# State-space stages: B and C rows by way of DRAM and broadcast loads, with deeper rings

## What was changed

The three bf16 parts, the picks, their PSUM banks and the copies of ScalarE go. TensorE projects 32 rows (16 of B, 16 of C), ScalarE copies them to SBUF in fp32, one DMA stores them to DRAM, and one DMA per row reads it back into all 128 partitions. The B rows have a ring of 4 in SBUF, the C rows and h one of 8. The exponentials get four PSUM banks in place of two. The softplus and its parts for the next sequence move about one state forward, and the input step u moves from after state 14 to before state 13 on GpSimd; the sum's lag on TensorE grows from 3 to 4 states. The tap diagonals share memory with hc.

```diff
-    RING = 4
-    LAG = RING - 1
-    AHEAD = 3
+    RING = 8
+    AHEAD = 4
+    SUMS = 4
+    LAG = 4
...
-        bsb = m.sb("bsb", [P, T])
+        bsb = m.sb("bsb", [P, AHEAD, T])
...
-        bank_b, bank_c = m.bank("bank_b"), m.bank("bank_c")
-        bank_d = [m.bank("bank_d0"), m.bank("bank_d1")]
+        bank_d = [[m.bank(f"bank_d{r}{c}") for c in range(HALVES)] for r in range(2)]
...
+            def store_rows(it, par):
+                sp.wait_ge(rows_ready.sem, rows_ready.at(it, 1))
+                sp.nop(nofuse=True)
+                sp.dma_start(rows_dram[par], rows[:, :]).then_inc(rows_stored.sem, 16)
+
+            def load_b(it, par, n):
+
+                if shared(n):
+                    if dBp_ready.positive(it, 2 * (n // SHARED)):
+                        sp.wait_ge(dBp_ready.sem, dBp_ready.at(it, 2 * (n // SHARED)))
+                        sp.nop(nofuse=True)
+                elif dBx_ready.positive(it, 2 * own_index(n - AHEAD) + 2):
+                    sp.wait_ge(dBx_ready.sem, dBx_ready.at(it, 2 * own_index(n - AHEAD) + 2))
+                    sp.nop(nofuse=True)
+                sp.dma_start(bsb[:, n % AHEAD, :], rows_dram[par, n, :].partition_broadcast(P))\
+                  .then_inc(b_loaded[n % AHEAD].sem, 16)
+
+            def load_c(it, par, n):
+
+                if hc_ready.positive(it, 2 * (n - RING) + 2):
+                    sp.wait_ge(hc_ready.sem, hc_ready.at(it, 2 * (n - RING) + 2))
+                    sp.nop(nofuse=True)
+                sp.dma_start(csb[:, n % RING, :], rows_dram[par, NSTATE + n, :].partition_broadcast(P))\
+                  .then_inc(c_loaded[n % RING].sem, 16)
+
+            def body(it, q, n0):
+                par = n0 % 2
+                sp.wait_ge(rows_stored.sem, rows_stored.at(it, 16))
+                sp.nop(nofuse=True)
+                for n in range(NSTATE):
+                    load_b(it, par, n)
+                    load_c(it, par, n)
+                    if n0 < LAST and n == 12:
+                        store_rows(it + 1, 1 - par)
...
             def body(it, q, n0):   # TensorE
-                pe.wait_ge(bc_ready.sem, bc_ready.at(it, 1))
                 for n in range(NSTATE):
-                    ... (picks of B[n] and C[n] into bank_b and bank_c)
+                    if more and n == LAG:
+                        project_z(it + 1, q + 1)
                     if n >= LAG:
                         accumulate(it, n - LAG)
...
-                            project_z(it + 1, q + 1)
-                        if n == 6:
                             project_bc(it + 1, 1 - par)
+                            project_dlt(it + 1, 1 - par)
                         if n == 7:
-                            project_dlt(it + 1, 1 - par)
-                        if n == 8:
                             project_dt(it + 1)
...
-                        if h_ready.positive(it, 2 * n - 1 + c):
-                            act.wait_ge(h_ready.sem, h_ready.at(it, 2 * n - 1 + c))
-                        act.activation(bank_d[c][:, :], delta[:, par, c, :], ACT.Exp,
+                        if h_ready.positive(it, 2 * (n - 2) + c + 1):
+                            act.wait_ge(h_ready.sem, h_ready.at(it, 2 * (n - 2) + c + 1))
+                        act.activation(bank_d[n % 2][c][:, :], delta[:, par, c, :], ACT.Exp,
                                        scale=decay[:, c, n:n + 1]).then_inc(dA_ready.sem, 1)
-                    act.activation(csb[:, n % RING, :], bank_c[:, :], ACT.Copy).then_inc(c_copied.sem, 1)
...
-                        if n == 5:
+                        if n == 4:
                             silu(it + 1, 1 - par, n0 + 1)
                         if n == 6:
-                            first_part(it + 1)
-                        if n == 7:
+                            copy_rows(it + 1)
                             copy_dlt(it + 1)
-                            second_part(it + 1)
+                        if n == 8:
+                            magnitude(it + 1, 0)
                         if n == 9:
-                            magnitude(it + 1, 0)
+                            magnitude(it + 1, 1)
...
-                            ve.wait_ge(b_ready.sem, b_ready.at(it, o + 1))
+                            ve.wait_ge(*row_loaded(b_loaded, it, n))
...
-                            ve.tensor_tensor(dBx[:, o % 2, c, :], u[:, par, c, :], bank_b[:, :],
+                            ve.tensor_tensor(dBx[:, o % 2, c, :], u[:, par, c, :], bsb[:, n % AHEAD, :],
                                              ALU.mult).then_inc(dBx_ready.sem, 1)
+                    if n0 >= 1 and n == LAG:
+                        skip_sum(it - 1, 1 - par)
...
                         # GpSimd
+                    if n == 13 and n0 < LAST:
+                        input_step(it + 1, 1 - par)
                     for c in range(HALVES):
-                        pool.wait_ge(c_copied.sem, c_copied.at(it, copy_index(n) + 1))
+                        pool.wait_ge(*row_loaded(c_loaded, it, n))
...
+                        if n == 11:
+                            step_size(it + 1, 1 - par, 0)
                         if n == 12:
-                            step_size(it + 1, 1 - par, 0)
-                        if n == 13:
                             step_size(it + 1, 1 - par, 1)
-                        if n == 14:
-                            input_step(it + 1, 1 - par)
```

More of the change, by code:

```diff
@@ L51, in counter, with state_space_phase @@
         return Counter(self.ctx, self.nc, self.prefix + name, per)
-def state_space_phase(nc, prefix, signals, turn, xT, x_dram, const, w):
+def state_space_phase(nc, prefix, signals, turn, xT, x_dram, const, w, rows_dram):
     NSTATE = 16
@@ L59, in state_space_phase @@
     R = w["w_dt"].shape[0]
-    BCR = 96
-    RING = 4
-    LAG = RING - 1
+    ROWS = 2 * NSTATE
+    RING = 8
+    AHEAD = 4
+    SUMS = 4
+    LAG = 4
     SHARED = 4
-    AHEAD = 3
     OWN = NSTATE - NSTATE // SHARED
-    COPIES = NSTATE + NSTATE // SHARED
     with ExitStack() as ctx:
@@ L70, in state_space_phase @@
         w_conv = m.sb("w_conv", [P, TAPS, HALVES, P])
[L71 to L74, removed]
+        w_bc = m.sb("w_bc", [P, HALVES, 3 * ROWS])
         w_dlt = m.sb("w_dlt", [P, HALVES, R])
@@ L83, in state_space_phase @@
         zs = m.sb("zs", [P, 2, HALVES, T])
-        part_a = m.sb("part_a", [BCR, T], BF16)
-        part_b = m.sb("part_b", [BCR, T], BF16)
-        bc = m.sb("bc", [BCR, 2, T], BF16)
+        rows = m.sb("rows", [ROWS, T])
         dlt = m.sb("dlt", [R, T])
@@ L99, in state_space_phase @@
         h = m.sb("h", [P, RING, HALVES, T])
-        hc = m.sb("hc", [P, RING, HALVES, T])
+        hc = m.sb("hc", [P, SUMS, HALVES, T])
         y = m.sb("y", [P, HALVES, T])
@@ L115, in state_space_phase @@
         a_ready = signals("a_ready")
-        diag_ready = signals("diag_ready")
         taps_ps = signals("taps_ps")
-        w_conv_ready = signals("w_conv_ready")
+        taps_ready = signals("taps_ready", 2)
         conv_ps = signals("conv_ps", 2)
@@ L124, in state_space_phase @@
         dlt_ps = signals("dlt_ps")
[L125 to L128, removed]
+        rows_ready = signals("rows_ready")
+        rows_stored = signals("rows_stored", 16)
         dlt_ready = signals("dlt_ready")
@@ L141, in state_space_phase @@
         u_ready = signals("u_ready", 2)
-        b_ready = signals("b_ready", OWN)
-        c_ready = signals("c_ready", COPIES)
-        c_copied = signals("c_copied", COPIES)
+        b_loaded = [signals(f"b_loaded{r}", 16 * NSTATE // AHEAD) for r in range(AHEAD)]
+        c_loaded = [signals(f"c_loaded{r}", 16 * NSTATE // RING) for r in range(RING)]
         dA_ready = signals("dA_ready", NSTATE * HALVES)
@@ L163, in state_space_phase, with diag @@
         block = ctx.enter_context(nc.Block())
-        N_LOADS = 9
+        N_LOADS = 7
         BASE = turn * SEQS
         LAST = SEQS - 1
+        def diag(c):
+            return hc[:, 0, c, :]
         def tokens(q, first=0, size=T):
@@ L171, in shared, with row_loaded @@
         def shared(n):
-            return n % SHARED == AHEAD
+            return n % SHARED == SHARED - 1
         def own_index(n):
             return n - n // SHARED
-        def copy_index(n):
-            return n + (n + AHEAD) // SHARED
+        def row_loaded(counters, it, n):
+            ring = len(counters)
+            return counters[n % ring].sem, counters[n % ring].at(it, 16 * (n // ring + 1))
         def passes(eng, body):
@@ L199, in _ @@
             sp.dma_start(w_dt[:, :], w["w_dt"]).then_inc(loaded.sem, 16)
-            sp.dma_start(part[:, :], w["part"]).then_inc(loaded.sem, 16)
             sp.dma_start(a_log[:, :, :], w["a_log"]).then_inc(loaded.sem, 16)
-            sp.dma_start(pick[:, :, :], w["pick"]).then_inc(loaded.sem, 16)
             sp.dma_start(w_out[:, :, :], w["w_out"]).then_inc(loaded.sem, 16)
@@ L206, in _ @@
             sp.wait_ge(loaded.sem, 16 * N_LOADS * (turn + 1))
```

(101 more changed lines are left out.)

## The program it belongs to

```python
xz = x @ W_in.T
xc, z = jnp.split(xz, 2, axis=-1)            # 256 inner channels each
xc = silu(depthwise_conv(xc, W_conv))        # 4 taps
dbc = xc @ W_xproj.T
dlt, Bm, Cm = dbc[..., :R], dbc[..., R:R + 16], dbc[..., R + 16:]
delta = jax.nn.softplus(dlt @ W_dt.T + b_dt)
deltaA = jnp.exp(delta[..., None] * A)                       # 16 states
deltaBx = delta[..., None] * Bm[:, :, None, :] * xc[..., None]
def step(h, inp):
    dA, dBx, c = inp
    h = dA * h + dBx
    return (h, jnp.einsum('bdn,bn->bd', h, c))
...
y = (ys + xc * D) * silu(z)
return y @ W_out.T
```

## The kernel as it stood

| quantity | value |
|---|---|
| median of 3 runs | 5616.74 us (5608.3 to 5619.32) |
| the profiled execution, its own time | 5614.01 us |
| its span | 5612.1 us |
| mean granted clock of TensorE | 0.966 of full speed |
| busy in 400 to 500 us (state space) | PE 77.63, DVE 77.40, POOL 81.17, ACT 62.42 us |
| busy in 900 to 1000 us (attention) | PE 96.01, DVE 80.24, POOL 78.78, ACT 68.71 us |
| moved by DMA, whole kernel | 401.74 MB |
| moved by DMA in 400 to 500 us | 0 GB/s |

### Its profile

The page is one execution under the profiler, slowest core; times in us unless marked ns, Lnnn a source line. Parts: engine busy times, 40 slices in busy tenths (PEclk is TensorE's granted clock), DMA queues, the critical chain, the costliest instruction groups (busy, mean ns, idle before and its releaser), DMA issues. The chain is left out here.

```text
span 5612.1 us, 115070 instructions
## 1 busy us (share of the span) xinstructions
PE 5032.5 (90%) x35572; PEld 2620.9 (47%) x35572; DVE 4228.8 (75%) x7371; ACT 3587.7 (64%) x6073; POOL 3942.2 (70%) x3460
## 2 busy tenths in 40 slices
PE   6777699999999999999999999999999966777798
PEld 2323255555555555555555555555555522332243
DVE  5777577877787778777878787878787835777666
ACT  5666467677766776777667766776677645666333
POOL 5777677777777777777777777777777715877400
PEclk8999899999999999999999999999999978999899
DMA  0000233334333443334333443334333300000000
GB/s 25 1 1 0 64 97 98 96 99 111 99 96 95 109 105 96 95 98 112 101 95 97 109 106 95 97 97 114 99 97 97 99 18 11 1 1 0 19 6 9
DMA packets 288616, 401.74 MB, mean 72 GB/s; under 512 B 99673, under 2 KB 107341, under 8 KB 288021
## 3 DMA queue, kind: packets, MB, share of 16 engines
q1 hardware_dynamic: 288468, 400.27, 28.3%
HBM read 24.72 MB, written 2.10 MB: 5 GB/s over the span
## 5 line engine op out<-in xcount | busy, mean ns | idle before, releaser
L1436 POOL TENSOR_TENSOR at_qn<-at_t,at_rn 128x512 f32<-128x512 f32 x768 | 961.4, 1273 | 575.9 <-ACT at_rn L1171 410.4
L1179 ACT ACTIVATE at_pr<-at_sc 128x384 f32<-128x384 f32 x768 | 396.3, 516 | 660.7 <-DVE at_sc L1306 660.2
L1302 DVE TENSOR_REDUCE at_mx<-at_bank_s 128x4 f32<-128x384 f32 x768 | 424.9, 553 | 510.8 <-PE at_bank_s L1006 509.4
L1006 PEld LDWEIGHTS at_bank_s<-at_qk 64*64 64x64 f32 x12288 | 530.7, 133 | 581.0 <-issue 581.0
L645 POOL TENSOR_TENSOR s_hc<-s_h,s_csb 128x512 f32<-128x512 f32 x512 | 637.0, 1268 | 234.1 <-DVE s_h L549 208.0
L1443 POOL TENSOR_TENSOR at_pr<-at_pr,at_rden 128x384 f32<-128x384 f32 x768 | 634.9, 827 | 219.4 <-DVE at_rden L1325 218.8
L1006 PE MATMUL at_bank_s<-at_qk 64*64 64x96 f32 x12288 | 676.0, 249 | 0.0
L262 PE MATMUL s_bank_y<-s_hc,ident 128*128 128x512 f32 x1024 | 543.6, 658 | 56.7 <-DVE s_y L507 56.7
L1417 POOL TENSOR_TENSOR at_sq<-at_sq 128x512 f32<-128x512 f32 x384 | 487.4, 1269 | 96.0 <-ACT at_sq L1161 96.0
L1016 PEld LDWEIGHTS at_bank_t<-ident,at_pr 128*96 128x96 f32 x3072 | 346.1, 126 | 405.1 <-issue 383.4
L1320 DVE TENSOR_REDUCE at_den<-at_pr 128x4 f32<-128x384 f32 x768 | 422.1, 550 | 142.9 <-ACT at_pr L1179 134.9
(11 more groups left out here) (189 smaller groups left out, 9703.4 us busy)
## 6 DMA issues: line engine op xcount, KB each, us to landing
at_qk<-at_qn SPq DMA_DIRECT2D x1536, 128.0 KB, 2.4
at_vals<-at_vtok SPq DMA_DIRECT2D x384, 192.0 KB, 2.5
at_vals<-at_vtok SPq DMA_DIRECT2D x384, 128.0 KB, 2.5
at_vals<-at_vtok SPq DMA_DIRECT2D x288, 64.0 KB, 2.1
at_xs<-xT SPq DMA_DIRECT2D x48, 128.0 KB, 2.3
at_w_qk<-in_at_w_qkv SPq DMA_DIRECT2D x96, 64.0 KB, 2.1
at_fs<-xT SPq DMA_DIRECT2D x48, 128.0 KB, 2.2
at_xs<-xT SPq DMA_DIRECT2D x48, 127.8 KB, 2.4
```

The source lines that it names most:

```text
L1006: mm = pe.matmul(bank_s[f][rows, i * KB:(i + 1) * KB], qk[rows, r, u, 0, LOOK + c:LOOK + c + QB], qk[rows, r, u, 1, c:c + KB], start=False ...
L1436: pool.tensor_tensor(qn[:, j, half, :], t[:, j, 2 * half, :], rn[:, :], ALU.mult)\
```

## On the chip

Change in run time: +1.7%.

The changed kernel took 5711.76 us (median of 4 runs, 5703.34 to 5716.99), the kernel before 5616.67 in the same session: 1.017 times as long, 95% interval 1.0152 to 1.0188. The forecast was 5433 us.

A forecast was written before the change was run, and what follows sets the result against it. GpSimd was to bound the stages: 59.8 us of multiplies plus 2.5 of bubbles make 62.3 us a sequence, a gain of 12.6; 7.5 gains twice, 189 us, less about 5, give 5433 us, range 5405 to 5495.

The forecast's parts named there:

- VectorE keeps 24 products of 0.678 us: Per state-space sequence, VectorE's input products keep their old duration; with 32 scans of 1.206 us they make 54.9 us.
- gain of 12.6 us: Middle of either state-space stage: one sequence falls from 74.92 to 62.3 us.
- milder: Way to slower: VectorE's product, both inputs in SBUF beside busy GpSimd, costs over 0.678 us; slower in all 0.04.
- backlog of two to four states: State-space stages: rings of eight for h and C keep GpSimd supplied over ACT table loads, silu block and skip sum.
- 2.5 us of bubbles: Idle time added per sequence for the step from one sequence to the next.
- GpSimd keeps 48 multiplies, 59.8 us: Per sequence: 32 by C, 8 shared inputs, 8 for step size, u and gate, at 1.245 us each.
- The waits for picks, 154.4 us: Whole kernel before: VectorE's waits for TensorE's pick of B, part of 222.1 us ahead of its 384 input products.
- the wait of 5.03 us: Kernel before, state-space row at 442.42: VectorE stands behind a pick of TensorE; GpSimd then idles 4.62 us.
- A load costs 1.04 us and fits: Per sequence, 32 loads of 256 KB at 252 KB a us take 33 us, under 60, four states ahead.
- the strongest way to slower: Rival: loads take 2.4 us without overlap, 77 us a sequence, kernel near 5670 us; slower in all 0.04.

## Looking back

### Why the prediction was wrong

The prediction said 5433 us, faster with a chance of 0.94; the kernel took 5711.76 us, 95 more than before. **The main cause: the change put B into SBUF, so VectorE's product u·B reads two SBUF operands while GpSimd, which is busy 82% of the middle of the stage, reads SBUF too, and the two hold each other up.** The product went from 678 to 1328 ns and GpSimd's multiply by C from 1268 to 1447 ns. With one input of the product taken from PSUM (the exponential in place of u) and every load left in place, the product took 669 ns and the changed kernel 5479.34 us, 232 less; with both inputs in SBUF and no load in the loop, the kernel before went to 5789.34 us, 173 more. In the changed kernel itself the same pair of products took 1.26 to 1.29 us where GpSimd stood (nearly) idle and 2.39 to 3.41 us where it ran. The Trainium skill, "SBUF — State Buffer", section "Who interferes with whom", states this rule for a VectorE instruction with two SBUF inputs beside a GpSimd one that reads SBUF; these runs agree, with the numbers above.

Point by point, each step of the prediction in short and then what became of it:

- **VectorE keeps 24 products of 0.678 us.** This is the step that failed. The duration was taken from a row whose second operand lay in PSUM and was carried to an operand in SBUF. It measured 1.328 us: 24 × 0.650 = 15.6 us more in each sequence, more than the whole gain of 12.6 us forecast for one. The prediction did name a dearer product, but as "milder" than slow loads, and gave it no price. Another row of the kernel before, the residual of a layer norm (`ln_res<-xT,x0T`, 128x512), has two SBUF inputs and takes 685 ns. It would not have warned: GpSimd does nothing in that stage (0.00 us busy in 4560 to 4630 us).
- **GpSimd is the bound, with a backlog of two to four states over the silu block and the skip sum, and 2.5 us of bubbles.** This step failed too, for want of following one order: the rings of eight hold h and C, but the ring of GpSimd's products hc kept its four slots. The lag of the sum grew from 3 to 4 states, and with it yz moved behind GpSimd's multiply of state 4. That multiply waits for a slot of hc, which TensorE frees by adding state 0. The change also put the z projection ahead of that sum (it stood behind state 5 before), and the z projection waits for the first half of ScalarE's silu block, whose second half waits for yz. Which of the two moves, the lag or the projection, weighs more was not tested. VectorE stood 10.69 us in the sequence shown, about 1.8 of them because the z projection ran at a granted clock of 0.50 and took 3.78 us, against 1.98 at 1.00 before; before the change, yz stood behind state 3, which needs no slot freed by the current sequence. With yz moved ahead of state 4 alone, the changed kernel took 5638.65 us, 73 less, and VectorE's waits for the exponential fell from 128.5 to 45.5 us.
- **GpSimd keeps 48 multiplies, 59.8 us, and a sequence takes 62.3 us.** With the two causes taken out together (one input of the product in PSUM, yz ahead of state 4) a sequence took 62.3 us and the kernel 5422.97 us, 10 below the forecast, with GpSimd busy 93% of the time. By these busy times GpSimd as the bound was right, under a condition that the change itself broke. That the length agrees to 0.1 us is partly luck: 93% of 62.3 us is 58.1 us of work and 4.2 of gaps, where 59.8 and 2.5 were forecast.
- **The waits for picks, 154.4 us, go.** They went: VectorE's waits ahead of its products fell from 222.1 to 13.7 us. But in the row read for it, the wait of 5.03 us, the pick itself took only 0.38 us. It came late because TensorE had sums and convolution matmuls ahead of it from 436.87 us on (the rows are below this list). So part of what was put down to the picks was TensorE's order, and the order of the engines is what then cost VectorE its 10.69 us.
- **A load costs 1.04 us and fits; the strongest way to slower is that it does not.** The loads took 3.6 to 4.4 us from issue to landing, longer than the 2.4 us read before from loads of half the size, but they overlapped, and neither VectorE nor GpSimd waited for one. With the fast product they ran at 131 GB/s at a DMA share of 0.47. The wrong rival was put first.

TensorE in the kernel before, ahead of VectorE's product at 442.42 us:

```profile
436.87 3.59 PE L262 MATMUL s_bank_y<-s_hc,ident 128*128 128x512 f32 x4 [4.15 <-DVE s_y L507]
440.29 1.87 PE L226 MATMUL s_bank_w<-xT,s_w_conv 128*128 x4
442.00 0.38 PE L292 MATMUL s_bank_b<-s_bc,s_pick 96*128 96x512 bf16 x1
```

The sum of one sequence closes, by the means of four in the middle of the first stage (211.24 to 511 us before, 212.8 to 543.9 us changed): 74.9 us before, − 14.6 for the waits ahead of the product (59.6 to 1.0 us in the four), − 1.4 for VectorE's two steps of the bf16 split, − 1.6 for smaller waits that went, + 16.1 for the product (679 to 1349 ns), + 9.0 for the scan's waits for the exponential (6.7 to 42.7) make 82.4 us, against 82.8 measured. So the change removed nearly 18 us a sequence from VectorE, and added 25.

The two causes overlap: taken out alone they gave 232 and 73 us, together 289 us. Why 17 us are in both was not traced.

### What to carry to other kernels

A duration read from a row belongs to its operands' places and to what the other engines do meanwhile: before moving an operand of VectorE from PSUM to SBUF, count its SBUF inputs and see whether GpSimd reads SBUF at the same time; if the count goes to two, price it at about twice (1.26 us a pair alone, 2.4 to 3.4 us beside GpSimd here). The move of the broadcast off TensorE gained only where one input of the product lay in PSUM: 5479.34 us, and 5422.97 with yz moved too. Both of those kernels left u out of the product, so they show what the move is worth and not a kernel to use; a layout with u or the row in PSUM was not tried, and the changed kernel's state-space stage already holds eight PSUM banks, all of them in use for exponentials, sums and projections. With yz moved alone, and the result intact, it took 5638.65 us, still 22 more than the kernel before. And when a lag or a ring changes by one, follow each instruction placed "at the lag" to the slot that the one before it waits for: here the place of yz, a step of 2.49 us, cost VectorE 6.66 us more of waiting in the sequence shown (10.69 against 4.03).

### What the runs showed that was not expected

- The slowdown is mutual but uneven: VectorE's 0.68 us product loses 0.65 us, GpSimd's 1.27 us multiply by C 0.18 us on average. Why it is uneven was not tested.
- 128 reads of one 2 KB DRAM row, spread to all partitions, held nothing up. With the fast product the DMA engines moved 131 GB/s at a share of 0.47, which is about 279 GB/s of busy time by division, not less than the 252 GB/s of the kernel before.
- TensorE got less work and a lower granted clock: over 150 to 550 us its busy time fell from 311.95 to 277.49 us and the clock from 0.93 to 0.83; with both causes removed the clock was 0.92. The z projection, behind 6.83 us of idleness in place of 1.70, took 3.78 us at 0.50 in place of 1.98 at 1.00, and it lies on the chain that VectorE waits for.
